# A graph network's dense pass with one last tile in place of five, row constants fetched after each product, and one mask on GpSimd

### What does this kernel compute?

```python
def _gcn_conv(x, W, b, src, dst, dinv):
    h = x @ W
    norm = dinv[src] * dinv[dst]
    agg = jax.ops.segment_sum(h[src] * norm[:, None], dst, num_segments=x.shape[0])
    agg = agg + (dinv * dinv)[:, None] * h
    return agg + b
...
x = _l2norm(_gcn_conv(node_embedding, W1, b1, src, dst, dinv))
def f(z):
    z1 = _l2norm(_gcn_conv(z, Wf1, bf1, src, dst, dinv))
    return _gcn_conv(z1, Wf2, bf2, src, dst, dinv) + z
k1 = f(x)
k2 = f(x + 0.5 * k1)
k3 = f(x + 0.5 * k2)
k4 = f(x + k3)
x = x + (k1 + 2.0 * k2 + 2.0 * k3 + k4) / 6.0
return _gcn_conv(x, W2, b2, src, dst, dinv)
...
x = _layernorm(x + gnn(x))
```

### What does the change do?

The last pass has one tile, in lane 0, whose loads and stores cover 40 partitions of two rows, the 80 rows that are left; its computation still covers 128 partitions. Lanes 1 to 4 have one tile fewer. The last pass's stores no longer wait for earlier stores of the same lane. SyncE's load of the row constants of a later unit waits for the product that read the buffer (e_product), and not for VectorE's step behind it (e_early). In round 0, GpSimd writes M0.

```diff
-    LAST_BASE = N - ROWS
+    REST = (N - (ITERS - 1) * ROWS) // G
+    assert N % G == 0 and 0 < REST <= P
...
-                    if not 0 <= n[0] < ITERS:
+                    if not 0 <= n[0] < (ITERS if l == 0 else ITERS - 1):
                         return None
...
+            def is_rest(n):
+
+                return isinstance(n[0], int) and n[0] == ITERS - 1
+
             def by_row(table, n, l):
-
-                base = min(n[0] * ROWS, LAST_BASE) if isinstance(n[0], int) else count(n, ROWS, 0)
+                if is_rest(n):
+                    return table[(ITERS - 1) * ROWS:N, :].rearrange("(p g) f -> p g f", g=G)
+                base = n[0] * ROWS if isinstance(n[0], int) else count(n, ROWS, 0)
                 return table[bass.ds(base, ROWS), :].rearrange("(p l g) f -> p l g f", p=P, l=LANES)[:, l]
 
-            assert N % (LANES * G) == 0
+            def parts(n):
+                return REST if is_rest(n) else P
...
                 def store(table, n, l, of, done, per_tile, m):
-                    if isinstance(n[0], int) and n[0] == ITERS - 1:
-                        wait(sp, done[l], 16 * count(n, per_tile, m))
-                    sp.dma_start(by_row(table, n, l), of).then_inc(done[l], 16)
+                    sp.dma_start(by_row(table, n, l), of[0:parts(n)]).then_inc(done[l], 16)
...
-                            sp.dma_start(xt[:, l, :, 0:D], by_row(x, after, l)).then_inc(x_in[l], 16)
+                            sp.dma_start(xt[0:parts(after), l, :, 0:D], by_row(x, after, l)).then_inc(x_in[l], 16)
...
-            POOL_ROW_L = [1, 3, 5]
+            POOL_ROW_L = [0, 1, 3, 5]
...
                         if s in ROW_L and u + 2 < UNITS:
-                            sp.wait_ge(e_early, u + (PROD_L.index(s) * UNITS + 1))
+                            sp.wait_ge(e_product, u + (PROD_L.index(s) * UNITS + 1))
                             row_loads(u + 2)
...
                 pool.wait_ge(prepared, 14)
+                pool.wait_ge(cleared, 3)
```

More of the change, by code:

```diff
@@ L544, in following @@
                         after = (n[0], n[1] + 1) if not isinstance(n[0], int) else (n[0] + 1, 0)
-                        if not isinstance(n[0], int) or after[0] < ITERS:
+                        if not isinstance(n[0], int) or after[0] < (ITERS if l == 0 else ITERS - 1):
                             wait_apart(sp, t0_out[l], count(n, 16, 16))
                             wait_apart(sp, res_done[l], count(n, 2, 1))
-                            sp.dma_start(xt[:, l, :, 0:D], by_row(x, after, l)).then_inc(x_in[l], 16)
+                            sp.dma_start(xt[0:parts(after), l, :, 0:D], by_row(x, after, l)).then_inc(x_in[l], 16)
                 def outputs(i, k):
@@ L567, in _ @@
                 for l in range(LANES):
[L568 to L571, removed]
+                    tiles = ITERS if l == 0 else ITERS - 1
+                    sp.wait_ge(t0_out[l], 16 * tiles)
+                    sp.wait_ge(wo_out[l], 32 * tiles)
+                    sp.wait_ge(we_out[l], 32 * tiles)
+                    sp.wait_ge(y_out[l], 16 * tiles)
             @block.tensor
```

### What did one profiled run look like?

How to read it: one execution, slowest core, us unless ns; L and a number is a source line. 1 busy time by engine, 2 the same in 40 slices (tenths; PEclk the granted TensorE clock), 3 DMA queues, 4 the chain that set the end, 5 groups by cost and what they waited for, 6 DMA issues and landing times. The chain is left out here.

```text
span 5096.5 us, 106859 instructions
## 1 busy us (share of the span) xinstructions
PE 4134.3 (81%) x26759; PEld 3545.7 (70%) x26759; DVE 3456.3 (68%) x10623; ACT 2972.4 (58%) x10552; POOL 2853.9 (56%) x2792
## 2 busy tenths in 40 slices
PE   5888888888888898888888756768788888776886
PEld 4777777877778888888888645664674674565476
DVE  5667666777777777777777545874684684687476
ACT  2555555666666666666666456556566786555633
POOL 2777777555554444444444344646556656776677
PEclk8999999999999999999999878879899999899999
DMA  1444444222222232222222242446456675665633
GB/s 58 115 122 121 113 121 120 104 104 106 104 105 107 106 110 106 108 106 108 106 108 108 74 118 63 134 124 195 150 163 182 211 219 175 204 213 176 194 103 87
DMA packets 555592, 656.88 MB, mean 129 GB/s; under 512 B 66275, under 2 KB 417686, under 8 KB 555349
## 3 DMA queue, kind: packets, MB, share of 16 engines
q1 hardware_dynamic: 494356, 511.51, 29.6%
q0 software_dynamic: 61120, 144.14, 11.9%
HBM read 254.50 MB, written 401.72 MB: 129 GB/s over the span
## 5 line engine op out<-in xcount | busy, mean ns | idle before, releaser
L668 ACT ACTIVATE square<-U 128x256 f32<-128x256 f32 x1600 | 652.8, 410 | 506.9 <-DVE U L734 400.6
L830 POOL TENSOR_TENSOR WO<-U,S 128x512 f32<-128x512 f32 x400 | 415.5, 1042 | 908.1 <-DVE S L762 827.1
L717 DVE TENSOR_TENSOR LO<-TB,HI 128x512 fp32r<-128x512 f32 x800 | 552.0, 690 | 418.2 <-ACT HI L653 412.4
L1258 PE MATMUL AB<-GA,SM 128*128 128x256 f32 (+1 forms) x2000 | 610.5, 389 | 259.1 <-DMA GA<-table_w,src_row 94.7
L1263 PE MATMUL AB<-CR,M 128*128 128x256 f32 (+1 forms) x2000 | 650.6, 409 | 195.0 <-ACT CR L1360 188.8
L653 ACT CAST HI<-TB 128x512 fp32r<-128x512 f32 x800 | 461.2, 577 | 580.0 <-PE TB L133 579.6
L1194 POOL DMA_INDIRECT GA<-table_w,src_row x600 | 586.3, 977 | 324.9 <-issue 190.0
L126 PE MATMUL MB<-nw_hi,LO 128*128 128x256 f32 x2400 | 689.1, 287 | 0.0
L126 PE MATMUL MB<-nw_lo,HI 128*128 128x256 f32 x2400 | 688.3, 287 | 0.0
L126 PE MATMUL MB<-nw_hi,HI 128*128 128x256 f32 x2400 | 687.5, 286 | 0.0
L1263 PEld LDWEIGHTS AB<-CR,M 128*128 128x128 f32 x2000 | 337.1, 201 | 407.5 <-ACT CR L1360 390.2
(11 more groups left out here) (311 smaller groups left out, 12422.6 us busy)
## 6 DMA issues: line engine op xcount, KB each, us to landing
table_w<-WO SPq DMA_DIRECT2D x400, 256.0 KB, 2.0
table_w<-ZT SPq DMA_DIRECT2D x300, 256.0 KB
B<-table_w SPq DMA_DIRECT2D x300, 256.0 KB, 3.8
table_w<-WE SPq DMA_DIRECT2D x200, 256.0 KB, 2.0
table_ws<-WS SPq DMA_DIRECT2D x200, 256.0 KB, 2.0
table_x<-xt SPq DMA_DIRECT2D x200, 132.0 KB, 1.8
xt<-in_x_dram SPq DMA_DIRECT2D x200, 128.0 KB, 2.3
out_dram<-Y SPq DMA_DIRECT2D x200, 128.0 KB, 1.7
```

Source lines behind the costliest of these rows:

```text
L668: sq = nc.scalar.activation(square[l][:, g, :], of, ACT.Square, scale=SHRINK_OF[s], accum_out=norm2[l][:, g:g + 1])
L717: nc.vector.tensor_tensor(LO[l][:, :, :, :], turn(k)[:, :].rearrange("p (b g r) -> p b g r", b=KB, g=G), HI[l][:, :, :, :].bitcast(fp32), ...
L830: nc.gpsimd.tensor_tensor(to[:, :, :], of[:, :, :], S[l][:, :].unsqueeze(2).to_broadcast([P, G, H]), ALU.mult).then_inc(w_done[l], 1)
L1258: nc.tensor.matmul(AB[v % 2][:, g, 0:w], SM[v % 2][:, g, :], GA[v][:, g, 0:w], start=True, stop=False)
```

### How long did it take before?

| | |
|---|---|
| median of 3 runs | 5095.57 us (5092.96 to 5098.54) |
| profiled execution | 5098.15 us, span 5096.5 us |
| busy: PE, PEld, DVE, ACT, POOL | 81%, 70%, 68%, 58%, 56% |
| DMA | 656.88 MB, mean 129 GB/s |
| granted TensorE clock, mean | 0.943 |
| window 2820 to 2890 us | PE busy 57.40 us, clock 0.86 |
| window 2890 to 2963 us (73 us) | PE busy 16.70 us, clock 0.59 |
| mask M0 on ACT (round 0), on POOL | 415 ns, 894 ns each |

### Did it help?

The edit saved 1.0% of the run time.

| | before | after |
|---|---|---|
| median of 6 runs each | 5097.06 us (5092.66 to 5103.56) | 5040.74 us (5034.65 to 5053.24) |
| ratio to before, 95% interval | | 0.9898 (0.9886 to 0.9910) |
| profiled execution, span | 5096.5 us | 5037.4 us |
| last output of the dense part issued | 2919.82 us | 2853.18 us |
| first gather of round 0 | 2959.15 us | 2892.98 us |

The kernel is about 1.0% faster: 5097 x 0.0102 is 52 us, with an interval of 46 to 58 us. The two spans differ by 59.1 us.

The account below looks back on a forecast made before the run. Of the change's three places, only the end of the dense part was taken to lie on the path that sets the end: 5095.6 - 62 (dense tail) - 1 (row constants), mask 0, gives 5032.6 us; 8 times in 10 between 5022 and 5041.

Parts of the forecast that it names:

- the mask: First round: moving the mask from ScalarE, where it fills idle time, to GpSimd changes 0 us, give or take 4.
- the dense tail: End of the dense part: dropping the last tiles of lanes 1 to 4 ends it 61.0 to 63.3 us earlier, taken as 62.
- the row constants: Round 7: SyncE's own issues hold up the row load, so moving its wait gains 0 to 4 us, likeliest 1.
- The pace of a last tile: End of the dense part: lane 4's last tile took 58.3 us from first table store to last output, its neighbours gone.
- the strongest way to a slower kernel: First round: GpSimd's masks delay gathers and sums over 1.25 us in each of 50 units, eating 63 us; slower: 0.01.

### Why was the prediction right in its main step and missed by the mask?

- **What it said.** 5033 us with a range of 5022 to 5041: 62 us from the dense tail, 1 us from the row constants, nothing from the mask. Measured were 5040.74 us and a ratio of 0.9898 (0.9886 to 0.9910) to before, which is 52 us less, at 46 to 58. The direction held; the gain was overrated by about 10 us, and by the ratio the result lies past the slow end of the range (5095.57 x 0.9898 = 5043.6 us).
- **The main cause is the dense tail, and its size held.** The aggregation starts behind the last dense output (its first gather came 39.3 us after it before, and 39.8 us after it in the changed kernel), and that output was lane 4's, which starts five steps after lane 0. With the last tiles of lanes 1 to 4 gone, lane 0's is the last. With this part alone the kernel took 5035.36 us, a ratio of 0.9879 (0.9863 to 0.9896), 62 us less. From a load that both kernels issue at the same place to the last output it was 206.0 us before, 144.8 us with the tail alone and 146.0 us in the changed kernel. The forecast was 61 to 63 us. The change also dropped the last pass's waits for earlier stores, but the kernel before shows no such wait that held a store up.
- **It is where the last tile starts, not how much work is left out.** With the last tiles of lanes 1 to 3 gone but lane 4's kept, the ratio was 0.9985 (0.9975 to 0.9994), and the stretch fell only from 206.0 to 192.1 us. Three quarters of the work gave 13.9 of the 60 us, 13.5 of them because the tile, left with no neighbour, ran faster (next point); the ratio shows an eighth of the gain.
- **The pace of a last tile was misread.** The prediction said that lane 4's last tile took 58.3 us "although its neighbours had left", and took that for the latency of a tile by itself. Its neighbours hadn't all left: lane 3 ran beside it for most of the time. A tile that was truly alone took 44.9 us. The sum was spared, because it also went by lane 0's own last tile, which took 60.6 us before and 61.5 us after. That these agree is in part luck: before, all neighbours stayed, at a granted clock of 1.00; after, they left one by one, at 0.72. The prediction had not weighed the one against the other.
- **The row constants were right.** The wait of 66.9 us for them looked like a prize, but where most of it lies SyncE waits for the round's result and then issues their load right behind a store, whatever the wait that the change moved. With that change alone TensorE's wait was 64.8 us and the ratio 0.9995 (0.9985 to 1.0005).
- **The failed step is the mask, put at 0, give or take 4.** Half of its reasoning held: on ScalarE the mask filled idle time, and without it the wait for VectorE's factor grew from 26.5 to 48.8 us in 42 units. The other half fell. The prediction compared 0.9 us for a mask and 2.3 us for two gathers (2.52 us, with the gaps between them, by the trace) with a unit of 3.9 us and saw slack. The mask alone on GpSimd made the first round last 214.1 us against 208.8, and the kernel's ratio 1.0014 (1.0004 to 1.0024). Two things had been left out. At the start of the round the gathers have no lead yet and the units aren't 3.9 us apart: everything waits for the first gathers, the first mask stands behind four of them (first sum 5.85 us after the first gather, against 4.0), and then two gathers and a mask, 3.32 us, set the pace where gathers alone took 2.52. That is 2.8 us of the 5.3 by the second unit. TensorE's clock also rose later in this start, about 19 us after the first gather against 14 (0.73 against 0.82 over the first 40 us). And GpSimd's mask slows VectorE beside it: the factor's instruction from 163 to 293 ns on average, the segment matrix from 283 to 343. How the 2.5 us after the second unit divide between clock and VectorE stays open. The mask put ahead of the gathers gave back 1.3 us of the changed kernel's 5.4, so the queue's order is not the main part. The prediction did name GpSimd's masks holding up gathers and sums as the strongest way to a slower kernel, called it remote and priced it at 63 us; the direction came true, at 5 us.
- **The rest is in the ratio's scatter.** 62 us for the dense tail, less 7 for the mask, plus 2 for the row constants, each by its own ratio with that part alone, is 57 us, inside the 46 to 58 us that the changed kernel shows. Its six runs spread over 18.6 us; no more can be told from them.

The Trainium skill, "DMA: Bandwidth & Descriptors", section "Issuing engine by pattern", puts indirect transfers on GpSimd. In this kernel each such issue held GpSimd for 0.95 us with 0.30 us between, two to a unit, so what else is put there comes on top of them.

### What carries over to other kernels?

In a pipeline of staggered lanes, look for the lane whose last tile ends last: the drain costs the distance in starts between the first and the last lane, and a remainder belongs in the lane that starts first. Before small work is moved to an engine with slack, take the slack from the start of a stage too, where queues fill and the engine may be the only one that runs, and look at what its neighbours' instructions cost while it works. A long wait is worth no more than the distance to what comes next to last: read the queue that issues the transfer before moving its wait.

### What did the runs show of the hardware?

**The same code took a different time in different executions, by the granted clock.** In 300 us of the dense part that the change doesn't touch, windows of the kernel before and of the changed kernel (PE busy, PEld, DVE, ACT, POOL, granted clock, DMA share, GB/s):

```profile
600.00:900.00 300.00, 251.50 (x1713) 229.64 (x1713) 204.22 (x608) 161.14 (x627) 212.52 (x196) 0.91 0.42 117
```

```profile
600.00:900.00 300.00, 248.19 (x1745) 224.84 (x1743) 207.92 (x621) 165.26 (x643) 213.84 (x197) 0.94 0.42 119
```

The clock was 0.91 against 0.94, and the changed kernel got through 1745 matmuls in the window against 1713. It arrived 6.55 us earlier at the same load, and over the profiles of all seven kernels here that load stood between 2707.2 and 2715.1 us. All seven have a granted clock of 0.92 to 0.94 over their first 1000 us and of 1.00 from 1000 to 2700 us, so the difference arises early: with 0.92 the load stood at 2709.6 to 2715.1 us (three kernels), with 0.93 or 0.94 at 2707.2 to 2711.2 us (four). The Trainium skill, "TensorE: Matmul & The Clock Gate", section "What's actually happening", says of a kernel's start that the number of matmuls at the lower clock varies from run to run; these traces show such a difference from 600 to 900 us too. A gain read from absolute times of one pair of traces carries this 8 us; one read between two marks around the change doesn't.

**A lone tile at the lower clock beat one with company.** The last tile by itself took 44.9 us at a granted clock of 0.54; with the others finishing around it, 58.3 to 61.5 us at 0.70 to 0.73; with all lanes busy, 60.6 us at 1.00. What the neighbours' share of each engine's queue adds was not taken apart.
